# Batched token lists, bias rows made on chip, and loads at other points in a graph-and-expert kernel

## The diff under test

The one-hots of the token lists are made in batches of 16 columns on VectorE; ScalarE multiplies the row one-hots by the token number, and TensorE multiplies column by column with one semaphore step for each batch. The mean of the two shared output biases is added into each of the 16 routed bias rows, since the four weights of a token sum to one: a matmul with 18 rows of biases makes each row on all partitions, ScalarE copies it into arena, and the matmul of the shared bias leaves the shared stage. GpSimd's preparation of that bias in the attend stage and the 4 MB broadcast load of the routed biases are gone. The first weights of the routed stage load after the attend stage, the first rows of the shared stage after the first routed block, two tiles of x after the last gather, and the projection of tile 47 stands ahead of the sum of tile 48.

```diff
...
+CB = 4 * TOP
+BATCHES = -(-T * TOP // CB)
...
-        logits, wk, slot_i, tok_i = views(wraw[:, :, :, :].rearrange("p a b n -> p (a b n)").bitcast(F16), [
-            ((T, EXPERTS), F32), ((T, TOP), F32), ((T, TOP), I32), ((RB + 4,), I32)])
+        logits, wk, slot_i, tok_i, b2_in, b2_w = views(wraw[:, :, :, :].rearrange("p a b n -> p (a b n)").bitcast(F16), [
+            ((T, EXPERTS), F32), ((T, TOP), F32), ((T, TOP), I32), ((RB + 4,), I32),
+            ((D,), F32), ((EXPERTS, P), F32)])
...
-        b2_sum = w_sb[0:1, 1, :]
-        b2_two = w_sb[0:1, 2:4, :]
-        b2_part = b2_two.rearrange("p a d -> p (a d)").bitcast(BF16).rearrange("p (a d) -> p a d", d=D)
-        b2_rows = agg_s[0:3, 0:D // 2].bitcast(BF16)
-        ones_rows = agg_ts[0:3, 0, 0:P // 2].bitcast(BF16)
...
+         oh_r, oh_v, oh_b, iota_r, iota_b, vcol, ebt, iota_sb) = views(big16, [
...
+            ((TOP, T), F32), ((TOP, T), F32), ((T, TOP), F32), ((T * TOP,), F16), ((T * TOP,), F16),
+            ((2, P, CB), F16), ((2, P, CB), F16), ((2, CB, RB), F16), ((P, CB), F16), ((RB,), F16), ((TG,), F32), ((ROUTED_SB, EXPERTS), F32), ((ROUTED_SB,), F32)])
...
+        wsb = big16[:, 2 * T * D - 8 * WL:].rearrange("p (w n) -> p w n", w=2)
+        b2r = arena[:, :].bitcast(F32).rearrange("p (e d) -> p e d", d=D)
+        yk = arena[:, :].bitcast(F32).rearrange("p (a k d) -> p a k d", a=4, k=TOP)
...
-            sp.wait_ge(s_hmv, 1)
             xt = lambda tab, t: tab[bass.ds(t * P, P), :]
-            sp.dma_start(b2_two, b2[EXPERTS:NE].unsqueeze(0)).then_inc(s_b2s, 16)
...
+            sp.wait_ge(s_agg, T + 1)
+            for t in range(2):
+                move_rows(t, t)
+            sp.wait_ge(s_wlo, NE)
+            sp.dma_start(b2_in[0:SHARED, :], b2[EXPERTS:NE]).then_inc(s_b2, 16)
+            sp.dma_start(b2_in[SHARED:NE, :], b2[0:EXPERTS]).then_inc(s_b2, 16)
+            for t in range(2, 8):
...
-            for q in range(3):
-                sp.wait_ge(s_b2p, 1)
-                sp.dma_start(b2_rows[q:q + 1, :], b2_part[:, q, :]).then_inc(s_b2r, 16)
...
-            sp.wait_ge(s_tok, 1)
+            sp.wait_ge(s_lgc, T)
             for j in range(2):
                 sp.dma_start(wsb[:, j, :], wtab[j]).then_inc(s_wl[j], 16)
-            sp.dma_start(b2r[:, :, :], b2[0:EXPERTS].unsqueeze(0).to_broadcast([P, EXPERTS, D])).then_inc(s_b2, 16)
...
+            sp.wait_ge(s_l2, 1)
             for w in range(2):
                 load_xs(w, w, 2)
                 load_x1(w, w)
...
+            pool.wait_ge(s_wlo, NE)
+            link(pool.tensor_copy(b2_w[0:NE], ident[0:NE, SHARED:NE].unsqueeze(2).to_broadcast([NE, EXPERTS, P])))
+            pool.memset(b2_w[0:SHARED], 1.0 / SHARED).then_inc(s_bw, 1)
             pool.wait_ge(s_bnv, 1)
             pool.tensor_tensor(bn_a[:, :], bn_v[:, :], mhalf[:, 0:KD], ALU.pow).then_inc(s_bnr, 1)
...
-            pool.wait_ge(s_b2s, 16)
-            link(pool.memset(ones_rows, 1.0))
-            link(pool.tensor_tensor(b2_sum, b2_two[:, 0, :], b2_two[:, 1, :], ALU.add))
-            link(pool.tensor_scalar(b2_sum, b2_sum, scale_w2[0:1], scale_h[0:1], ALU.mult, ALU.mult))
-            for q in range(3):
-                link(pool.tensor_copy(b2_part[:, q, :], b2_sum))
-                if q < 2:
-                    link(pool.tensor_tensor(b2_sum, b2_sum, b2_part[:, q, :], ALU.subtract))
-            pool.sem_inc(s_b2p, 1)
...
-            def places(t, g, wait):
-                for k in range(TOP):
-                    if wait:
-                        dve.wait_ge(s_inv, t * TOP + k + 1 - TOP)
-                    nc.vector.tensor_scalar(oh_r[:, k, :], iota16[:, :], r_f[:, bass.ds(t, 1), k:k + 1].rearrange("p a k -> p (a k)"), None, ALU.is_equal)
-                    nc.vector.tensor_scalar(oh_b[:, k, :], iota_b, b_f[:, bass.ds(t, 1), k:k + 1].rearrange("p a k -> p (a k)"),
-                                            vcol[:, bass.ds(t - g * TG, 1)], ALU.is_equal, ALU.mult).then_inc(s_ohr, 1)
-            places(0, 0, False)
-            for g in range(GROUPS):
-                with dve.Fori(max(1, g * TG), min(T, (g + 1) * TG)) as t:
-                    places(t, g, True)
-            dve.wait_ge(s_inv, T * TOP + 1)
+            def places(i):
+                b, at, n = i % 2, i * CB, min(CB, T * TOP - i * CB)
+                if i >= 2:
+                    dve.wait_ge(s_inv, i - 1)
+                nc.vector.tensor_tensor(oh_r[:, b, :, 0:n], iota_r[:, :, 0:n], r_h[:, at:at + n].unsqueeze(1).to_broadcast([P, P, n]), ALU.is_equal).then_inc(s_ohr, 1)
+                nc.vector.tensor_tensor(oh_b[:, b, 0:n, :], iota_b.unsqueeze(1).to_broadcast([P, n, RB]),
+                                        b_h[:, at:at + n].unsqueeze(2).to_broadcast([P, n, RB]), ALU.is_equal).then_inc(s_ohb, 1)
+            for i in range(BATCHES):
+                places(i)
+            dve.wait_ge(s_inv, BATCHES + 1)
...
-                    dve.wait_ge(s_b2, 16)
+                    dve.wait_ge(s_b2c, EXPERTS)
...
+            for j in range(4):
+                act.wait_ge(s_x1st[j], 16 * ((T + 3 - j) // 4))
+            for j in range(2):
+                act.wait_ge(s_xnst[j], 16 * ((T + 1 - j) // 2))
+            for e in range(EXPERTS):
+                act.wait_ge(s_b2m, e + 1)
+                nc.scalar.activation(b2r[:, e, :], bank[6 + e % 2][:, :], ACT.Copy).then_inc(s_b2c, 1)
             act.wait_ge(s_topv, 1)
             nc.scalar.activation(vec_a, vec_a, ACT.Exp).then_inc(s_exp2, 1)
+            for i in range(BATCHES):
+                act.wait_ge(s_ohr, i + 1)
+                if i >= 2:
+                    act.wait_ge(s_inv, i - 1)
+                for t in range(i * CB // TOP, min(T, (i + 1) * CB // TOP)):
+                    c = t * TOP % CB
+                    last = nc.scalar.activation(oh_v[:, i % 2, :, c:c + TOP], oh_r[:, i % 2, :, c:c + TOP], ACT.Copy, scale=vcol[:, t % TG:t % TG + 1])
+                last.then_inc(s_ohv, 1)
...
-            with pe.Fori((MAX_FROM + NE) // 2, T // 2) as h:
+            with pe.Fori((MAX_FROM + NE) // 2, T // 2 - 1) as h:
                 pair(h)
+            gather_sum(T - 2, 1)
+            for t in (T - 3, T - 2):
+                turn(t)
+                project(t)
+            gather_sum(T - 1, 0)
             turn(T - 1)
             project(T - 1)
...
+            pe.wait_ge(s_bw, 1)
+            pe.wait_ge(s_b2, 32)
+            for e in range(EXPERTS):
+                if e >= 2:
+                    pe.wait_ge(s_b2c, e - 1)
+                nc.tensor.matmul(bank[6 + e % 2][:, :], b2_w[0:NE, e, :], b2_in[0:NE, :], start=True, stop=True).then_inc(s_b2m, 1)
...
-            for g in range(GROUPS):
+            for i in range(BATCHES):
+                g = i * CB // (TOP * TG)
                 o = bank[4 + g // 2][:, g % 2 * RB:(g % 2 + 1) * RB]
-                with pe.Fori(g * TG, min(T, (g + 1) * TG)) as t:
-                    for k in range(TOP):
-                        pe.wait_ge(s_ohr, t * TOP + k + 1)
-                        nc.tensor.matmul(o, oh_r[:, k, :], oh_b[:, k, :], start=False, stop=False).then_inc(s_inv, 1)
+                pe.wait_ge(s_ohb, i + 1)
+                pe.wait_ge(s_ohv, i + 1)
+                for c in range(min(CB, T * TOP - i * CB)):
+                    mm = nc.tensor.matmul(o, oh_v[:, i % 2, :, c], oh_b[:, i % 2, c, :], start=False, stop=False)
+                mm.then_inc(s_inv, 1)
...
-                        if u == 0:
-                            nc.tensor.matmul(bank[4 + q][:, :], ones_rows, b2_rows, start=True, stop=False)
                         for part, v in ((0, hhs), (0, hls), (1, hhs)):
-                            mm = nc.tensor.matmul(bank[4 + q][:, :], v[:, u, q * P:(q + 1) * P], W2[:, part, u % KH, :], start=False,
+                            mm = nc.tensor.matmul(bank[4 + q][:, :], v[:, u, q * P:(q + 1) * P], W2[:, part, u % KH, :], start=(u == 0 and part == 0 and v is hhs),
...
```

More of the change, by code:

```diff
@@ L7 @@
 F16 = mybir.dt.float16
-BF16 = mybir.dt.bfloat16
 I32 = mybir.dt.int32
@@ L197, in gnn_ffn @@
         xn_row = views(arena[:, 12288:], [((2, 2 * D), F16)])[0]
-        b2_sum = w_sb[0:1, 1, :]
-        b2_two = w_sb[0:1, 2:4, :]
-        b2_part = b2_two.rearrange("p a d -> p (a d)").bitcast(BF16).rearrange("p (a d) -> p a d", d=D)
-        b2_rows = agg_s[0:3, 0:D // 2].bitcast(BF16)
-        ones_rows = agg_ts[0:3, 0, 0:P // 2].bitcast(BF16)
         G = (T, EXPERTS)
-        (probs, hot, tmp_a, tmp_b, cum_a, cum_b, rank_s, mask16, rev16, top_v, vec_a, vec_b, r_f, b_f, tval,
-         oh_r, oh_b, iota_b, vcol, ebt, iota_sb) = views(big16, [
+        (probs, hot, tmp_a, tmp_b, cum_a, cum_b, rank_s, mask16, rev16, top_v, vec_a, vec_b, r_f, r_h, b_h,
+         oh_r, oh_v, oh_b, iota_r, iota_b, vcol, ebt, iota_sb) = views(big16, [
@@ new lines, in gnn_ffn @@
```

(45 more changed lines are left out.)

## What the kernel has to compute

```python
def layernorm(x): return (x - mean(x)) / sqrt(var(x) + 1e-5)      # over the 512 features

# x: (6250, 512) f32; src, dst: 106250 edges sorted by dst, self loops among them
# GNN part
h  = layernorm(x)
xw = h @ W.T
norm = dinv[src] * dinv[dst]                       # dinv = 1/sqrt(degree)
agg  = segment_sum(norm[:, None] * xw[src], dst) + b
agg  = batch_norm(agg, gamma, beta)                # over the 6250 nodes
x1 = x + (gelu(agg) + h)
# expert part, on xn = layernorm(x1)
p = softmax(xn @ gate_w.T)                         # 16 experts
top_v, top_i = top_k(p, 4); top_v = softmax(top_v)
routed = sum_k top_v[:, k] * (gelu(xn @ re_w1[e] + re_b1[e]) @ re_w2[e] + re_b2[e]),  e = top_i[:, k]
shared = mean_j(gelu(xn @ se_w1[j] + se_b1[j]) @ se_w2[j] + se_b2[j])   # 2 shared experts
return x1 + routed + shared
```

## The kernel as it stood

| | |
|---|---|
| time, median of 3 runs | 2680.46 us (2680.01 to 2680.74) |
| the profiled execution | 2678.25 us, span 2676.5 us |
| busy share: TensorE, its weight load, VectorE, ScalarE, GpSimd | 78%, 50%, 59%, 33%, 51% |
| gather and sum by tile, with what leads to it | up to about 1288 us |
| batch norm and attend stage | 1288 to 1490 us |
| top four, ranks, starts | 1490 to 1556 us |
| token lists (L983, L984, L1471) | 1556 to 1640 us |
| routed stage | 1647 to 2343 us |
| shared stage | 2343 us to the end |
| VectorE, two operands, f32, 128x784 and 1x1824 (L911, L953) | 975 ns and 2045 ns |
| row one-hots of the token lists (L983), VectorE, 128x128 | 249 ns each, 196 of them |
| median landing time of the indirect gathers from ytab | 3.7 us |
| granted TensorE clock, 1530 to 1650 us and 1680 to 1830 us | 0.50 and 1.00 |
| 16 DMA engines, 1650 to 1680 us | 81% busy, 311 GB/s |

### Profiler output for the unedited kernel

One profiled execution on the slowest core, in us unless ns is written; L12 is line 12 of the kernel. 1 busy time (PEld: TensorE's weight loads), 2 busy tenths in 40 slices (PEclk: granted clock), 3 DMA queues, 4 the chain that ended last, 5 costly groups with the idle time before them and its releaser, 6 DMA issues.

```text
span 2676.5 us, 56323 instructions
## 1 busy us (share of the span) xinstructions
PE 2082.0 (78%) x13423; PEld 1343.1 (50%) x13424; DVE 1578.5 (59%) x3986; ACT 880.5 (33%) x1816; POOL 1359.4 (51%) x1539
## 2 busy tenths in 40 slices
PE   7427777776766766667599265999999999989998
PEld 7403333333333333333489212767667766766665
DVE  8863444443334445443488896666566566657777
ACT  7640111111111101111499200455445445534333
POOL 1237777776777777777233001333333333367676
PEclk9999998898998888889655555999999999999999
DMA  6177888877777888887266403565656556578887
GB/s 228 55 260 236 272 270 272 263 248 217 236 213 246 291 286 296 292 283 254 76 235 229 167 0 149 173 201 183 196 189 199 194 185 199 185 241 288 279 285 253
DMA packets 232862, 590.38 MB, mean 221 GB/s; under 512 B 30721, under 2 KB 50049, under 8 KB 228098
## 3 DMA queue, kind: packets, MB, share of 16 engines
q0 software_dynamic: 99840, 327.24, 39.6%
q1 hardware_dynamic: 66770, 138.83, 14.6%
q10 hardware_dynamic: 66224, 124.01, 13.0%
HBM read 454.68 MB, written 135.27 MB: 220 GB/s over the span
## 4 chain that ended last, share of the span: by engine, by line
PE 44%; issue 15%; DMA 13%; DVE 11%; POOL 8%; DVEq 5%; ACT 3%; ACTq 1%; SPq 0%; POOLq 0%
PE bank L1493 12%; PE bank L1511 10%; DMA arena<-ytab,idx 9%; POOL arena L541 6%; PE bank L1361 6%; PE bank L1480 4%; PE bank L1553 3%; PE bank L1436 3%; DMA big<-xntab 2%; DVE arena L1085 2%; PE bank L1420 2%; DVE sel L771 2%; PE bank L1428 1%; PE bank L1388 1%; ACT wraw L1125 1%
## 5 line engine op out<-in xcount | busy, mean ns | idle before, releaser
L541 POOL DMA_INDIRECT arena<-ytab,idx x832 | 811.2, 975 | 350.6 <-issue 202.3
L1361 PE MATMUL bank<-arena,sel 128*128 x1664 | 498.2, 437 | 219.5 <-SPq L398 195.9
L1493 PE MATMUL bank<-big 128*128 128x256 f16 (+1 forms) x3792 | 438.4, 274 | 13.6 <-issue 12.3
L1361 PEld LDWEIGHTS bank<-arena,sel 128*128 x1664 | 175.9, 106 | 531.6 <-issue 463.5
L1493 PEld LDWEIGHTS bank<-big 128*128 128x128 f16 x3792 | 370.2, 99 | 90.9 <-issue 19.6
L769 DVE COPY idx<-src_i x416 | 83.5, 201 | 516.4 <-PE bank L1361 444.6
L1511 PE MATMUL bank<-big 128*128 128x512 f16 x1296 | 297.4, 379 | 0.0
L594 POOL DMA_INDIRECT big<-xntab,idx x220 | 211.0, 959 | 124.8 <-POOL idx L590 88.2
L590 POOL COPY idx<-wraw 128x2 int32 (+1 forms) x110 | 20.1, 182 | 487.0 <-DVE big L1010 332.3
L1163 ACT ACTIVATE agg_ts<-bank 128x512 f32<-128x512 f32 x49 | 29.3, 597 | 696.6 <-PE bank L1381 696.6
L623 POOL DMA_INDIRECT big<-btab,idx x196 | 209.5, 1069 | 94.4 <-issue 40.1
(11 more groups left out here) (266 smaller groups left out, 2824.0 us busy)
## 6 DMA issues: line engine op xcount, KB each, us to landing
btab<-big ACTq DMA_DIRECT2D x108, 512.0 KB, 4.6
wraw<-in_w ACTq DMA_DIRECT2D x68, 512.0 KB, 7.2
wtab<-wspl ACTq DMA_DIRECT2D x18, 1024.0 KB, 5.9
big<-wtab SPq DMA_DIRECT2D x18, 1024.0 KB, 4.9
arena<-ytab,idx POOLq DMA_INDIRECT x832, 3.7
big<-in_x SPq DMA_DIRECT2D x7, 1792.0 KB, 18.7
ytab<-arena SPq DMA_DIRECT2D x49, 256.0 KB, 2.1
yself<-ytab ACTq DMA_DIRECT2D x49, 256.0 KB, 7.8
```

What stands on the lines that cost most here:

```text
L541: pool.indirect_dma_start(rows[:, k, :], None, ytab, bass.IndirectOffsetOnAxis(ap=idx[:, k:k + 1], axis=0)).then_inc(s_gather[q], 16)
L1361: mm = nc.tensor.matmul(agg_b[par][:, :], weights(q), rows_flat[:, bass.ds(slot * (PACK * 2 * D) + (2 * q + part) * D, D)], start=(opens a ...
L1493: mm = nc.tensor.matmul(o, w1_parts[:, u, k, m * P:(m + 1) * P], x_hl[:, 0:nq, v, k, :], start=(k == 0 and u == 0 and v == 0), stop=(k == ...
```

## Measured

The edit saved 1.6% of the run time.

The kernel now takes 2635.15 us (median of 4 runs, 2633.93 to 2637.90); the kernel before, run beside it, 2680.24 us. The ratio is 0.9836, 95% interval 0.9819 to 0.9853: 44 us or 1.6% faster.

| Stage, from ... to | before, us | after, us | difference |
|---|---|---|---|
| start to the end of the last projection's copy | 1288.8 | 1285.4 | -3.4 |
| batch norm and attend, to the first operation on the gate logits | 202.9 | 192.1 | -10.8 |
| top four, ranks, starts | 65.2 | 65.2 | 0.0 |
| token lists | 83.8 | 65.1 | -18.6 |
| end of the lists to the first rows taken | 23.3 | 11.6 | -11.7 |

The account below looks back on a forecast made before the run. The prediction took the kernel as a row of stages where single engines hold the chain; 16 + 11 + 7 + 12 + 9 - 1 = 54 us less turns 2680 into 2626 us, 80% range 2604 to 2643.

Parts of the forecast that it names:

- Token lists: Token lists, bound by VectorE's pairs of one-hots: batches keep the elements and drop the fixed cost, 84 to 68 us, minus 16.
- First gather of the routed stage, freed of the loads around it: Start of the routed stage: gather took 15.1 us behind 6 MB of loads, others 3.7; loads moved or gone, minus 11.
- Attend stage without the stall for the shared bias: Attend stage: GpSimd's bias preparation and three row moves hold it up, 21.4 us between transposes against 3.4; minus 12 us.
- Early projection: Behind the last gather: one of two projections moves ahead of it, where TensorE waits anyway; minus 7 us.
- Bias matmul of the shared stage: Shared stage: this matmul is 2.7% of the last 351 us of the chain; its removal gives minus 9 us.
- The 16 bias rows made on chip: Beside VectorE's top four: matmuls need 16 us, or 31 at half clock, fit under 33 us; 1 us allowed as cost.

## Review

### Why the prediction was right within its range and wrong in two of its steps

The forecast was 2626 us with a range of 2604 to 2643; measured were 2635.15. It expected 54 us less and got 44 to 45. The chance of 0.95 that it gave to faster came true in direction, clear of the interval, but the gain is 1.6%, where the forecast lay at 2.0%. **The main cause is the batched token lists, then the first gather of the routed stage that no longer shares the DMA engines with a 4 MB broadcast load, then the stall that went from the attend stage**: 18.6, 11.7 and 10.8 us of the 44.3 between the two profiles. Point by point, each by the change between the two profiles:

- **Token lists: forecast 16 less, measured 18.6, right.** Before, VectorE made 196 pairs of one-hots of 249 and 334 ns; after, 13 batches of two operations. The forecast priced the row one-hots at 1.2 us (1.22 measured) and the block one-hots, where one operand stands still innermost, at the full-width rate with 4.0 us (3.95 measured, with the overlap 3.87 on the chain). Before, a pair took 0.427 us on the chain (83.8 us for 196), after, 0.313 us (16 pairs in 5.0 us). The elements are the same, 392 operations became 26; how much of a small operation's time is a fixed cost no run took apart. With the old lists put back into the new kernel the stage took 83.8 us again and the kernel 2651.5 us, some 14 us more than the new one by the ratios to the kernel before. The Trainium skill, Vector Engine (DVE) Microarchitecture Reference, section 5.1, tells of one element read 16 times by a two-source op with 2-byte operands that ran at 1×, the rate without a faster mode. The trace agrees: 3648 elements took 3951 ns with one operand standing still for 228 elements, 1.9 times the 2052 ns of the run in which it did not.
- **First gather of the routed stage, freed of the loads around it: forecast 11 less, measured 11.7, right.** It landed in 3.50 us, 15.14 before. With the loads at their old points but without the broadcast it landed in 6.8 us: 8.4 us belong to the broadcast, 3.3 to the load points.
- **Attend stage without the stall for the shared bias: forecast 12 less, measured 10.8; the term was 15 and a cost was left out.** With the bias preparation removed from the old kernel (beside the bias matmul) the stage was 15.0 us shorter and the kernel 12 us faster than without the matmul alone. The change pays back 2.4 us for a constant of 2048 elements that GpSimd makes behind the stage while VectorE waits for it; the forecast counted no cost for the new constants. About 2 us more went to a row store at the end of the stage in this profile alone: four variants of the new kernel were 12.3 to 12.8 us shorter than the old one here.
- **Early projection (that of tile 47 moved ahead of the sum of tile 48): forecast 7 less, net 1.3 in two kernels that differ in this alone. This step failed.** It took the time ahead of the last sum as free, "where TensorE waits anyway". It was not free: what TensorE does there frees the ring slots that the last gathers need. The stretch behind the last rows did shrink by 6 us (13.8 to 7.8), but the last two gathers were issued 4.9 us later (the first of them at 1271.1 us, with the old order at 1266.2). Over four profiles with the early projection GpSimd waited 1.6 to 5.1 us there, against 0.3 without it, so the net is 1 to 5 us. The times can't resolve it: with the old order the kernel took 2634.8 us, with the new 2635.2. Of the 3.4 us that the first stage is shorter in the profiles of before and after, 2.1 lie within its scatter.
- **Bias matmul of the shared stage: forecast 9 less, measured 0. This step failed.** It read the 2.7% that the matmul had on the chain of waits as time to be won. Left out of the old kernel, it changed nothing: 2679.7 us, a ratio of 0.9992 (0.9982 to 1.0001), the stage 332.2 us, 333.0 with it, and the chain went over to GpSimd's row gathers and the loads of rows. A share of the chain is an upper bound; the next chain was as long.
- **The 16 bias rows made on chip: forecast 1 us more, measured 0, right in the mechanism.** The matmuls took 28 us of TensorE at a granted clock of 0.50, and the last ended 5 us before TensorE was wanted for ranking the tokens; the stage took 65.2 us before and after.

In the two profiles the two failed steps took 15 us from the 54 of the forecast, and the uncounted constant and the row store 4 us. Against that the lists (2.6 us), the gather (0.7), the stall (3) and the bias rows (1) gave more than was priced, and the first stage was 2.1 us shorter by scatter. The errors cancelled by half: with the first group alone 2626 would have become 2645, just outside the range. That the three large terms were priced well is the prediction's merit; that the range held is in part luck.

### What to carry to other kernels

A group's share of the chain of waits is the most that its removal can give; look at what stands behind it (here GpSimd's gathers, as long a chain as TensorE's) before counting it. Work moved into an engine's idle time is free only if nobody waits for that engine's releases: in a ring fed by gathers, work put into the consumer's gap delays the slot that the next gather waits for. A one-hot that is made for a matmul has one layout that is fast for VectorE and one that is fast for TensorE's moving operand; price both engines before choosing, since here the layout nearly twice as fast on VectorE made the kernel 17 us slower.

### What the runs showed of the hardware

- **A standing innermost operand nearly halved VectorE's f16 rate.** 3648 f16 elements with one operand held for 228 elements: 3951 ns; with neighbours innermost in all operands: 2052 ns. The row one-hots, with an operand broadcast in an outer dimension only, kept the faster rate: 2048 elements in 1218 ns, 0.59 ns each against 1.08.
- **A moving operand at a stride of 16 f16 elements took TensorE twice as long.** 228 columns: 418 ns against 201 ns, both at a granted clock of 0.50 (1.2 GHz). In both kernels the stationary operand had the same stride of 16; its weight loads took 148 and 167 ns at that clock, against 105 ns for neighbours in the kernel before. The Trainium skill, SBUF — State Buffer, section "Door 1: The DMA port swizzle", in its note on cachelines, says that consecutive accesses to one 16-byte line are fast and each crossing to a new line pays. The trace fits that: at 32 bytes a step, each element lies in a line of its own.
- **A broadcast load weighed more than its bytes on a gather beside it.** With 3.5 MB of plain loads beside it the first gather landed in 6.8 us, with 7.5 MB, of which 4 were the broadcast, in 13.9 to 15.1 (three profiles), alone in 3.5. Worked out from these: 0.9 us for each plain MB, 1.8 to 2.1 for each MB of the broadcast. Whether its small source or its kind of packets does it was not tried.
